# A value bias folded into the output row by products on TensorE, and new instruction orders, in a graph transformer kernel

**Profile.** One profiled execution on the slowest core, in us unless ns is written; L12 is line 12 of the kernel. 1 busy time (PEld: TensorE's weight loads), 2 busy tenths in 40 slices (PEclk: granted clock), 3 DMA queues, 4 the chain that ended last, 5 costly groups with the idle time before them and its releaser, 6 DMA issues.

```text
span 225.9 us, 5868 instructions; the slowest of 8 cores (224.2 to 225.9 us)
## 1 busy us (share of the span) xinstructions
PE 213.4 (94%) x2028; PEld 203.0 (90%) x2028; DVE 181.3 (80%) x708; ACT 176.5 (78%) x448; POOL 123.0 (54%) x121
## 2 busy tenths in 40 slices
PE   7599899999999999999999999999999999999980
PEld 7499889899999999999999999999889989899870
DVE  2568999989596455783364599999999999999995
ACT  2488999999999996678799945898799878744630
POOL 2258569696795974754551660151832385665412
PEclk9799999999999999999999999999999999999997
DMA  4689701410200103300000050000000000000005
GB/s 113 192 174 247 207 7 46 129 38 25 75 0 18 56 0 96 94 0 3 0 3 0 1 166 24 3 0 0 3 4 0 4 0 0 4 3 0 0 3 186
DMA packets 10684, 10.87 MB, mean 48 GB/s; under 512 B 800, under 2 KB 10528, under 8 KB 10528
## 3 DMA queue, kind: packets, MB, share of 16 engines
q1 hardware_dynamic: 10656, 10.50, 16.9%
HBM read 9.45 MB, written 1.05 MB: 46 GB/s over the span
## 4 chain that ended last, share of the span: by engine, by line
PE 67%; DVE 22%; issue 4%; DMA 2%; POOL 1%; ACT 1%; DVEq 0%; SPq 0%; POOLq 0%
PE bank L832 33%; PE bank L970 9%; PE bank L911 6%; PE bank L936 5%; DVE bank L1156 3%; DVE stats L1195 3%; PE bank L930 3%; PE bank L1000 2%; DVE x L1266 2%; PE bank L949 2%; DMA x<-in_x 2%; DVE xn L1207 2%; DVE x L1212 2%; PE bank L986 2%; PE bank L882 2%
## 5 line engine op out<-in xcount | busy, mean ns | idle before, releaser
L1156 DVE CUSTOM_DVE_ANT_0 bank<-bank,bias 128x128 f32<-128x128 f32 x152 | 39.0, 321 | 7.3 <-PE bank L986 5.3
L1088 ACT ACTIVATE e<-bank,neg_max 128x128 f32<-128x128 f32 x128 | 36.4, 406 | 0.6 <-DVE neg_max L1156 0.6
L777 POOL TENSOR_TENSOR rstd<-var_eps,minus_half 128x2 f32<-128x2 f32 (+1 forms) x26 | 18.1, 698 | 32.2 <-DVE var_eps L1202 31.9
L832 PE MATMUL bank<-xT,w_w 128*128 128x256 f32 x240 | 35.0, 287 | 0.3 <-ACT xT L1056 0.2
L832 PEld LDWEIGHTS bank<-xT,w_w 128*128 128x128 f32 x240 | 30.5, 188 | 1.1 <-ACT xT L1056 0.9
L832 PE MATMUL bank<-w_o,xT 128*128 128x256 f32 x192 | 28.8, 289 | 0.1
L970 PE MATMUL bank<-w_w,hT 128*128 128x256 f32 x192 | 28.6, 289 | 0.0
L812 POOL TENSOR_TENSOR hT<-h,hT 128x512 fp32r<-128x512 f32 x16 | 20.8, 1307 | 13.0 <-ACT hT L1109 12.9
L802 POOL TENSOR_TENSOR xT<-xn,xT 128x512 fp32r<-128x512 f32 x12 | 15.5, 1294 | 19.5 <-ACT xT L1048 16.3
L832 PE MATMUL bank<-xT,w_q 128*128 128x256 f32 x144 | 25.1, 292 | 0.6 <-DVE p L1152 0.6
L832 PEld LDWEIGHTS bank<-w_o,xT 128*128 128x128 f32 x192 | 24.8, 189 | 0.4 <-issue 0.2
(11 more groups left out here) (95 smaller groups left out, 529.0 us busy)
## 6 DMA issues: line engine op xcount, KB each, us to landing
stage<-in_L_gnn_w SPq DMA_DIRECT2D x8, 256.0 KB, 3.8
rows_all<-in_rows SPq DMA_DIRECT2D x1, 1536.0 KB, 14.1
x<-in_x SPq DMA_DIRECT2D x3, 256.0 KB, 5.8
out<-x SPq DMA_DIRECT2D x3, 256.0 KB, 2.7
adj<-in_adj SPq DMA_DIRECT2D x4, 128.0 KB, 6.9
stage<-in_L_gnn_WcT SPq DMA_DIRECT2D x2, 256.0 KB, 2.8
stage<-in_L_gnn_Wo SPq DMA_DIRECT2D x2, 256.0 KB, 2.9
x<-in_x SPq DMA_DIRECT2D x2, 128.0 KB, 2.9
```

The costliest lines, as they stand in the source:

```text
L777: nc.gpsimd.tensor_tensor(rstd[s][:, g], var_eps[s][:, g], minus_half[:, g], ALU.pow).then_inc(rstd_ready.sem, 1)
L832: last = mm(dst, *pair, start=n == m == c == 0, stop=n == len(PAIRS) - 1 and c == C - 1, skip_group_check=True)
L1088: last = activation(e[:, item(s, l, i) % E_RING, g, :], by_block(u)[:, g], ACT.Exp, scale=-1.0, bias=neg_max[turn(s, l)][:, b, n:n + 1])
L1156: return V.tensor_tensor_reduce(out=scores, in0=scores, in1=mask, op0=ALU.add, op1=ALU.min, scale=-scale, scalar=least, accum_out=neg)
```

**Timings so far.**

| what | value |
|---|---|
| median of 3 runs | 228.73 us (228.01 to 228.75) |
| the profiled execution's own time | 227.79 us |
| span of its slowest core | 225.9 us (all cores 224.2 to 225.9) |
| PE busy | 213.4 us, 94% of the span |
| DVE busy | 181.3 us, 80% |
| ACT busy | 176.5 us, 78% |
| POOL busy | 123.0 us, 54% |
| fillers on TensorE, line 882 | 52, busy 8.9 us |
| chain that ended last | PE 67%, DVE 22%, issue 4%, DMA 2% |

**Task.**

```python
def _L0_gnn_ref(x, adj_matrix, edge_attr_matrix, ...):
    nx = _ln(x, ln1_g, ln1_b)
    q = (nx @ wq + bq).reshape(b, s, H, HD).transpose(0, 2, 1, 3)
    k = (nx @ wk + bk).reshape(b, s, H, HD).transpose(0, 2, 1, 3)
    v = (nx @ wv + bv).reshape(b, s, H, HD).transpose(0, 2, 1, 3)
    ...
    attn = jax.nn.softmax(scores, axis=-1)
    out = jnp.einsum('bhqk,bhkd->bhqd', attn, v)
    out = out.transpose(0, 2, 1, 3).reshape(b, s, d)
    x1 = residual + (out @ wo + bo)
    n2 = _ln(x1, ln2_g, ln2_b)
    mlp = jax.nn.gelu(n2 @ w1 + b1, approximate=False) @ w2 + b2
    return x1 + mlp
```

**Patch.** The value bias of layer 0 is no longer added behind the transposition. A new step `fold` on TensorE multiplies the bias, broadcast as a stationary operand, with the raw output weight while that lies in its staging buffer, and adds the row `bo0` by a third product; `fold_out` on VectorE copies the result to where the output row was, and `add_row` of layer 0 waits for it. `T_hi` and `T_lo` of `0a` now take the plain branch, one instruction over the whole tile instead of two with a bias; those of `3a` stay as they were. The rows come in two transfers, one row onto one partition and eleven rows onto all. All five lists of `ORDER` are new; the beginnings of two are shown. A few durations in the table that places the fillers are new too.

```diff
+FIRST_ROWS = 1
...
-UNFOLDED = ("0a", "3a",)
+FOLDED = {"o0": 0}
+UNFOLDED = ("3a",)
...
     "SP":
-        "load.0.0.1 load.0.0 load.1.0 load_cols.0.0 w_load.0.0 w_load.1.0 w_load.2.0 load.2.0 load_adj.0.0 w_load.4.0 w_load.3.0 load.3.0 "
...
+        "load.0.0.1 load.0.0 w_load.0.0 load.2.0 load_cols.0.0 w_load.1.0 load_adj.0.0 load.1.0 w_load.2.0 load_adj.2.0 w_load.3.0 w_load.4.0 "
+        "load_rows.0.0 load.3.0 load_adj.1.0 w_load.4.3 w_load.4.1 load_adj.3.0 w_load.4.2 load_rows.1.0 w_load.5.0 w_load.5.1 w_load.5.3 "
...
     "PE":
-        "T.0.0 T.1.0 k.0.0 q.0.0 k2.0.0 q2.0.0 v.0.0 S.0.0 S.0.0.1 S.0.0.2 T.2.0 S.0.0.3 v2.0.0 v.1.0 q.1.0 k.2.0 k.1.0 v2.1.0 k2.1.0 P.0.0 "
...
+        "T.0.0 k.0.0 T.2.0 q.0.0 k2.0.0 q2.0.0 T.1.0 S.0.0 S.0.0.1 S.0.0.2 S.0.0.3 fold.0.0 q.1.0 v.0.0 k.1.0 P.0.0 v2.0.0 q2.1.0 v.1.0 "
...
-    op("load_rows", 0, 0, 0)
+    for part in range(2):
+        op("load_rows", part, 0, 0)
...
+            if JOBS[k][0] in FOLDED:
+                deps.append(("fold", 0, FOLDED[JOBS[k][0]], 0))
...
+        if name in FOLDED:
+            l = FOLDED[name]
+            op("fold_out", 0, l, 0, op("fold", 0, l, 0, *loads, consts, ("load_cols", 0, 0, 0), ("load_rows", 0, 0, 0)))
...
-        row = op("add_row", s, "0", 0, *nx, ("load_rows", 0, 0, 0))
+        row = op("add_row", s, "0", 0, *nx, ("fold_out", 0, 0, 0))
...
-                    sp.dma_start(rows_all[:, :, :], t["rows"].unsqueeze(0).broadcast_to([P, len(ROWS), D])).then_inc(rows_in.sem, 16)
+                    src = t["rows"][0:FIRST_ROWS, :] if s == 0 else t["rows"][FIRST_ROWS:len(ROWS), :]
+                    if s == 0:
+                        sp.dma_start(own_rows[0:1, :, :], src.unsqueeze(0)).then_inc(rows_in[0].sem, 16)
+                    else:
+                        sp.dma_start(rows_all[:, FIRST_ROWS:len(ROWS), :], src.unsqueeze(0).broadcast_to([P, src.shape[0], D])).then_inc(rows_in[1].sem, 16)
...
+                if l == "0":
+                    pool.wait_ge(*emptied(("fold", 0, int(l), 0)))
...
+                elif name == "fold":
+
+                    j = JOB[f"o{l}"]
+                    pe.wait_ge(*w_in[slot_of[j, 0, 0]].at(("w_load", j, 0, 0)))
+                    pe.wait_ge(cols_in.sem, 16)
+                    pe.wait_ge(rows_in[0].sem, 16)
+                    enter(op)
+                    for c in range(C):
+                        mm(flat(op, D), cols[f"bv{l}"][:, c:c + 1].broadcast_to([P, P]), staged(j, 0)[:, c, :], start=c == 0, stop=False)
+
+                    last = mm(flat(op, D), ident[0:1, 0:1].broadcast_to([1, P]), own_rows[0:1, 0, :], start=False, stop=True)
...
+                elif name == "fold_out":
+                    row = rows[f"bo{l}"]
+                    filled_by(("fold", 0, l, 0))
+                    taken_by(("fold", 0, l, 0), V.tensor_copy(row, flat(("fold", 0, l, 0), D)))
```

More of the change, by code:

```diff
@@ L84 @@
            "store": (500, 2150)},
-    "PE": {"T": (436, 601), "k": (956, 1121), "q": (956, 1121), "v": (956, 1121), "S": (1050, 1200), "P": (436, 601), "O": (298, 463),
+    "PE": {"T": (436, 601), "k": (956, 1121), "q": (956, 1121), "v": (956, 1121), "S": (1050, 1200), "fold": (1290, 1460), "P": (436, 601), "O": (298, 463),
            "o": (956, 1121), "h": (956, 1121), "y": (956, 1121), "qk": (956, 1121), "S1": (444, 609), "P1": (218, 383),
@@ L91 @@
     "DVE": {"square": (370, 450), "floor": (220, 310), "bias": (370, 450), "edges": (220, 310), "stats": (1080, 1110), "T_lo": (600, 680), "v_rest": (602, 680), "mask": (980, 1110), "P_lo": (598, 677), "O_out": (534, 612), "o_add": (790, 870),
-            "y_add": (609, 692), "mask1": (457, 595), "p_inv": (90, 150), "rescale": (400, 480), "apply": (650, 730), "centre": (400, 480), "w_lo": (600, 682), "w_lo_dve": (600, 690)},
+            "y_add": (609, 692), "mask1": (457, 595), "p_inv": (90, 150), "rescale": (400, 480), "apply": (650, 730), "fold_out": (400, 480), "centre": (400, 480), "w_lo": (600, 682), "w_lo_dve": (600, 690)},
     "POOL": {"consts": (850, 980), "rstd": (720, 720), "affine": (2580, 2680), "add_row": (1240, 1300),
@@ L99 @@
 STEP_IN = {("T_full", "0"): (905, 1000), ("T_full", "0m"): (905, 1000), ("T_full", "0a"): (722, 825), ("T_full", "3a"): (722, 825),
-           ("T_hi", "0"): (524, 630), ("T_hi", "0m"): (524, 630), ("T_hi", "0a"): (905, 1000), ("T_lo", "0a"): (760, 840), ("T_hi", "3a"): (905, 1000), ("T_lo", "3a"): (760, 840), ("T_hi", 3): (524, 630),
+           ("T_hi", "0"): (524, 630), ("T_hi", "0m"): (524, 630), ("T_hi", "3a"): (905, 1000), ("T_lo", "3a"): (760, 840), ("T_hi", 3): (524, 630),
            ("qk_out", 4): (490, 600),
@@ L108 @@
 MOVED = {"load": 900, "load_adj": 450, "load_cols": 200, "load_rows": 6000, "w_load": 900}
-MOVED_FIRST = {("load", 0): 1000, ("load", 1): 1400, ("load", 2): 1400, ("w_load", JOB["k0"]): 1500, ("w_load", JOB["q0"]): 1500, ("w_load", JOB["w1"]): 1300}
+MOVED_FIRST = {("load", 0): 1000, ("load", 1): 1400, ("load", 2): 1400, ("load_rows", 0): 100, ("w_load", JOB["k0"]): 1500, ("w_load", JOB["q0"]): 1700, ("w_load", JOB["w1"]): 1300}
 START, COLD = 730, 12500
@@ L125 @@
     "SP":
[4 rows of a table removed]
[4 rows of a table added]
     "PE":
[19 rows of a table removed]
-    "ACT":
[20 rows of a table removed]
-    "DVE":
[24 rows of a table removed]
-    "POOL":
[10 rows of a table removed]
[19 rows of a table added]
+    "ACT":
[20 rows of a table added]
+    "DVE":
[24 rows of a table added]
+    "POOL":
[10 rows of a table added]
 }
 TAKER = {"T": "T_lo", "k": "k_out", "q": "q_out", "v": "v_rest", "S": "exp", "P": "P_lo", "O": "O_out", "o": "o_add", "h": "gelu",
-         "qk": "qk_out", "S1": "exp1", "P1": "P1_out", "u": "u_out", "A": "o_add", "y": "y_add"}
+         "qk": "qk_out", "S1": "exp1", "P1": "P1_out", "u": "u_out", "A": "o_add", "y": "y_add", "fold": "fold_out"}
 def graphs(s, l):
@@ L294, in normalised @@
         if rescaled(s, l):
-            centred = [op("centre", s, l, b, stats[b % len(stats)], ("load_rows", 0, 0, 0)) for b in range(B)]
+            centred = [op("centre", s, l, b, stats[b % len(stats)], ("load_rows", 1, 0, 0)) for b in range(B)]
             return [op("rescale", s, l, b, rstd[b % len(rstd)], centred[b]) for b in range(B)]
         nx = [op("apply", s, l, g, rstd[g]) for g in graphs(s, l)]
-        return [op("affine", s, l, 0, *nx, ("load_rows", 0, 0, 0))] if l == 3 else nx
+        return [op("affine", s, l, 0, *nx, ("load_rows", 1, 0, 0))] if l == 3 else nx
     def attention(s, l, x):
@@ L338, in one_head @@
         A = [op("A", s, l, g, PT, u) for g in graphs(s, l)]
-        row = [op("add_row", s, l, 0, ("T", s, l, 0), ("load_rows", 0, 0, 0))] if l == 4 else []
+        row = [op("add_row", s, l, 0, ("T", s, l, 0), ("load_rows", 1, 0, 0))] if l == 4 else []
         return normalised(s, l, *(op("o_add", s, l, g, A[g], inv, *row, ("o_add", s, l, g - 1) if g else None) for g in graphs(s, l)))
@@ L350, in graph @@
         nx = normalised(s, "mid", op("o_add", s, 0, 0, o, row))
-        row = op("add_row", s, "mid", 0, *nx, ("load_rows", 0, 0, 0))
+        row = op("add_row", s, "mid", 0, *nx, ("load_rows", 1, 0, 0))
         t = split(s, "0m", *nx)
@@ L361, in graph @@
         t = split(s, 3, *x)
-        row = op("add_row", s, 3, 0, ("T", s, 3, 0), ("load_rows", 0, 0, 0))
+        row = op("add_row", s, 3, 0, ("T", s, 3, 0), ("load_rows", 1, 0, 0))
         o = attention(s, 3, t)
@@ L382, in step @@
     if (at, s) in APART and (name, l) in STEP_APART:
-        return (*STEP_APART[name, l], 500 if name == "load" else 0)
+        return (*STEP_APART[name, l], 700 if name == "load" else 0)
     return (*STEP_IN.get((name, l), STEP[name]), moved)
@@ L486, in in_stream @@
 def in_stream(op):
-    return not op[0].startswith("w_") and op[0] not in ("consts", "load_cols", "load_rows")
+    return not op[0].startswith(("w_", "fold")) and op[0] not in ("consts", "load_cols", "load_rows")
 def takes_bank(op):
@@ L560, in build @@
             at += n
+        own_rows = sb("own_rows", [P, FIRST_ROWS, D], F32)
         rows_all = sb("rows_all", [P, len(ROWS), D], F32)
@@ L661, in build @@
         cols_in = signal("cols_in", "load_cols", 16)
-        rows_in = signal("rows_in", "load_rows", 16)
+        rows_in = [signal(f"rows_in{part}", "load_rows", 16, lambda op, part=part: op[1] == part) for part in range(2)]
         w_in = [signal(f"w_in{n}", "w_load", 16, lambda op, n=n: slot_of[op[1], op[2], op[3]] == n) for n in range(STAGES)]
@@ L745, in _ @@
                         sp.wait_ge(*lo_ready(j, c))
+                        if JOBS[j][0] in FOLDED:
+                            sp.wait_ge(*filled.at(("fold", 0, FOLDED[JOBS[j][0]], 0)))
                     src = JOBS[s][1]
@@ L781, in _ @@
                     if first_of["affine", l] == op:
-                        pool.wait_ge(rows_in.sem, 16)
+                        pool.wait_ge(rows_in[1].sem, 16)
```

(8 more changed lines are left out.)

**Estimate beforehand.** The prediction took TensorE, busy for 94% of the span, to bound the kernel. Its terms, +1.15 - 0.4 - 0.8 - 0.4 = -0.45 us, gave 228.3 us, with a range of 226.5 to 230.1 us.

**Effect.** The kernel now needs 0.76% more time.

The changed kernel took 230.31 us (230.06 to 230.44, 4 runs) against 228.55 us for the kernel before in the same rounds: 1.0076 times, with a 95% interval of 1.0046 to 1.0106. A second measurement, beside the decisive experiment, gave 1.0083 (1.0056 to 1.0111). The change makes the kernel 1.8 us slower.

A forecast was written before the change was run, and what follows sets the result against it.

The forecast's parts named there:

- The way named as the strongest to the other side: Somewhere in the full stretches new lists fit worse, added products and waits paid fully: 230.2 us; slower by over 0.5%: 0.25.
- The scores half a microsecond earlier: First scores, at 16.68 us before, start about half a microsecond earlier, giving VectorE its masks earlier: 0.4 us gained.
- Fillers turned into work: Eight TensorE fillers before 14.2 us, 1.2 us in all, mostly become work: about 0.8 us gained.
- The fold at 1.15 us: Three f32 products of 385 ns each on TensorE, once, add some 1.15 us; one VectorE copy, estimated at 0.4 us.
- The relief of ScalarE: One eviction instead of two per stream saves ScalarE 1.3 us between 25 and 40 us; TensorE gains 0.4 us.
- The tail, "not shortened": At the kernel's end, bound by VectorE and ScalarE, steps are reordered but take no less time; no gain counted.

The follow-up runs named there:

- the decisive experiment: The changed kernel with the last eight of the first attention's sixteen masks moved ahead in VectorE's list, run again: 229.06 us, 1.0016 times the kernel before.

**Why the prediction was wrong.**

The forecast was 228.3 us, a hair faster than before, with 230.1 us as the top of the range; measured were 230.31 us. The way named as the strongest to the other side, new lists that fit the chip worse in a full stretch (230.2 us), is what happened, but neither the stretch nor the engine was named.

**The main cause.** The new VectorE list breaks up the masks of the first attention. Behind the first eight stand the fourth stream's statistics, and behind the next four the copy of the folded row and a bias and an edge step of other streams. Sixteen masks that ran in 4.03 us took 7.58 us. The chain of waits runs through them in both kernels, and it is back on TensorE 13.1 us after the first mask instead of 8.5 us (medians of the cores). With only the last eight of the sixteen masks put back ahead of these steps, and the fold, the fillers and all else kept, the kernel took 1.0016 times the kernel before (0.9998 to 1.0034), where the changed kernel took 1.0083 (1.0056 to 1.0111) in the same rounds: 1.4 us of 1.8 us. On six of the eight cores the chain there was then TensorE's alone. Masks in one piece are not enough by themselves: with the old beginning of all five lists they ran in 4.03 us too, and the kernel took 1.0110 times the kernel before (1.0066 to 1.0154). There the single row for the fold came late, TensorE waited 1.66 us for it on the slowest core, and the granted clock was at half for the 6.9 us that followed.

**What makes the break so long.** Of the 3.55 us some 1.6 us are two instructions held up. `var_eps`, the last step of the fourth stream's statistics and 0.17 us by itself, took 1.21 us on the slowest core and ended within 0.03 us of a GpSimd instruction on all eight cores; `bias`, the bias step and 0.42 us by itself, took 1.10 us across another. The Trainium skill, page "SBUF — State Buffer", section "SBUF: two separate sides", calls the port pair that VectorE shares with GpSimd an exclusive lock. Whichever starts first holds it for its whole instruction, a GpSimd instruction on one side, and on the other a VectorE instruction in a 2-port mode or, against a GpSimd instruction that reads SBUF, one with two SBUF inputs. By that rule the trace agrees: `bias` reads two tiles in SBUF and began behind the GpSimd instruction, and the masks, which read one bank of PSUM and one tile of SBUF, kept their 0.33 us beside the GpSimd instructions that ran just before the one that held up `var_eps`. That `var_eps` runs in such a mode is inferred from its being held, and no trace shows the mode. Stretch and order were removed together with the masks put first; how the 1.4 us divide between them was not tried.

**The scores half a microsecond earlier, a gain of 0.4 us.** They started 0.3 us earlier in the median core (15.7 to 15.4 us), though the first transposition was 1.1 us earlier: the way from there to the scores grew by 0.8 us. What this was to bring, earlier masks, was undone by the list behind it. This is the step that failed: the argument stopped at the first mask's start and never read the VectorE list up to the last mask, though the prediction itself called VectorE nearly full just behind it, from 25 us on.

**Fillers turned into work, a gain of 0.8 us.** The opposite was so: 26 filler instructions instead of 10 stand between the first transposition and the scores, and the first values' products went behind the scores. But little of the loss can be theirs, unless a gain elsewhere hides it: the kernel with the masks first keeps all 26 fillers and the new place of the products and took 1.0016 times the kernel before. Fewer fillers were tried only together with the whole old beginning of the lists, which made the row late (1.0110), so their own price stays open.

**The fold at 1.15 us.** It was mis-sized: an f32 product is two instructions, so the 48 of the row read were 24 products, and the fold was busy 1.8 us. In full it would have moved the sum from -0.45 to +0.2 us. Yet its price in this kernel isn't that: with two of the three products left out, 1.1 us of work, the time stayed (1.0075 against 1.0076), because VectorE set the pace there; 0.6 us of the work taken out shows as idle time of TensorE behind the scores (2.6 us instead of 2.0). Nor was the kernel faster without them once the masks stood first (1.0036, 1.0011 to 1.0061, against 1.0007, 0.9979 to 1.0034). In the old lists the fold did cost: on the cores where its row was in time, the stretch from the scores to the last `A` grew by 1.1 to 1.4 us. A busy share of 94% over the span did not say whether a product is paid; its place in the lists did.

**The relief of ScalarE, a gain of 0.4 us.** With the new lists and the bias added the old way the kernel took 1.0095 times the kernel before, with the new bias 1.0076. The difference is of the size forecast and inside the two intervals, so it is not shown. With the masks put first in both the pair is 1.0043 and 1.0016 in the same rounds, 0.6 us, the intervals still overlapping. Even that need not be the relief: without the fold VectorE's instructions between 15 and 30 us were stretched by 1.53 us, with it by 0.22 us (means of the cores). The term also had its place wrong. The pairs of evictions that became one instruction began at 33.8, 46.8, 62.9 and 91.4 us on the slowest core before, so that only the first stream's 0.32 us, not 1.3 us, lay in the stretch from 25 to 40 us where ScalarE was full.

**The tail, "not shortened".** It grew by 0.35 us (6.3 to 6.7 us from the last `A` to the end), where the new VectorE list puts a `rescale` of the third stream between the last stream's statistics and its centring. It is as large as the 0.4 us that putting the masks first does not give back, but it isn't the only thing left there: with the masks first the stretch from the scores to the last `A` was still 0.4 us longer than before (203.3 against 202.9 us), and the scores began 0.4 us earlier in one profile of that kernel and no earlier in the other. This was read from the traces alone.

**What to carry to other kernels.**

Where instruction lists are fixed, follow the chain through every engine's new list up to the last link, not to the first: a group of instructions that a later step needs whole (here sixteen masks) is done only with its last member, and what is put between its members delays it. Here the group ended 3.6 us later than in one piece, and putting it together again gave 1.4 us back. Steps of VectorE that GpSimd can hold up are risky there, since they can take as long as GpSimd's instruction, here 1.21 us instead of 0.17. And price added work by taking it out alone, in the place where it stands: here 1.1 us less of products on an engine that is 94% busy gave nothing.

**What was unexpected of the hardware.**

A `TENSOR_SCALAR` over two columns, 0.17 us by itself, took 1.21 us beside a GpSimd instruction of 1.27 us, and is counted as busy. So VectorE's busy time of 183.1 us after, against 181.3 us before, holds waiting: with the masks put first, and no instruction less, it was 181.9 us (median of the cores). Leaving out work did not make a kernel faster and may have made it slightly slower: with the masks first, 1.0007 with the two products and 1.0036 without them, intervals overlapping, and VectorE's stretched time between 15 and 30 us went from 0.14 to 1.69 us.

The granted clock fell in the middle of a kernel. With the old beginning of the lists TensorE waited 1.66 us for a late row on one core, until 18.3 us into the span, and a microsecond later the granted clock was 0.5, the level of 1.2 GHz, for 6.9 us. Eight instructions of one step took 2.08 us there, and 1.22 us on a core whose clock stayed full. With the old lists and the fold a wait of 1.97 us was followed by 3.4 us at that level. Each of the two was its kernel's slowest core, whose time is the kernel's.
